# A gated two-attention kernel on 8 cores: the second attention as one row of 1232 keys, its norm split

## What was changed

The sixteen heads' scores lie in one row of 16 x 77 = 1232 columns. They are computed in four parts (heads 0-3, 4-8, 9-13, 14-15), each in its own bank. In the last three parts VectorE subtracts the minimum and ScalarE takes one exponential of the whole part. The row is turned in ten blocks of 128 that cut across heads; a block covers at most three heads, and is weighed against values that are picked out for its rows by products with a shifted identity and masked by `spans`. All blocks add into one bank, and one reciprocal and one multiplication divide all heads. The second norm is split: Wq is centred early, once; the residual itself is turned and projected, and the product is then multiplied by the deviations' reciprocals, which a product broadcasts along columns, and gets its bias. The expert norm subtracts the mean and turns at once, and multiplies afterwards.

```diff
+PARTS = ((0, 4), (4, 9), (9, 14), (14, 16))
+KEY_BLOCKS = ((0, 1), (2, 3, 4), (5, 6, 7), (8, 9))
...
-WARM = {"start": 9, "keys": 7, "drain": 2, "second_norm": 11,
-        "second_queries": 1, "expert_norm": 9, "expert_tokens": 2}
+WARM = {"start": 9, "keys": 7, "drain": 2, 
+        "expert_norm": 6, "expert_tokens": 2}
...
+def first_head(b):
+    return min(b * P // CTX, H - 3)
+def rows_of(b):
+    return min(P, H * CTX - b * P)
+def head_spans():
+    at = np.arange(P)[:, None, None] + P * np.arange(LAST_BLOCK + 1)[None, :, None]
+    heads = np.array([first_head(b) for b in range(LAST_BLOCK + 1)])[None, :, None] + np.arange(3)[None, None, :]
+    return (at // CTX == heads).astype(np.float32).reshape(P, -1)
...
+        row_min_c = sb("row_min_c", [P, H])
+        rsum_c = sb("rsum_c", [P, H])
+        probs_c = head_keys_a[:].rearrange("p a h c -> p (a h c)")
+        key_of = values_a[:].rearrange("c h d -> c (h d)")[:, 0:CTX + P]
+        flat_values = keys_t[:].rearrange("p e h n -> p (e h n)")[:, 0:27 * (LAST_BLOCK + 1)].rearrange("p (b j d) -> p b j d", j=3, d=HC + 1)
+        late_probs_t, early_probs_t = (tile[:].rearrange("p e h n -> p (e h) n") for tile in (probs, probs_t))
...
+        TURNED, WEIGHED = (QK, Y, T, S), QK + 1
...
+        def part_scores(g):
+            first, last = PARTS[g]
+            return ps[:, S + g, 0:(last - first) * CTX]
+        def part_probs(g):
+            first, last = PARTS[g]
+            return probs_c[:, first * CTX:last * CTX]
+        def turned_probs(b):
+            return early_probs_t[:, b] if b < 8 else late_probs_t[:, b - 8]
+        def turned_part(g):
+            n = len(KEY_BLOCKS[g])
+            tile, at = (early_probs_t, KEY_BLOCKS[g][0]) if g < 3 else (late_probs_t, 0)
+            return tile[:, at:at + n], ps[:, TURNED[g], 0:n * P].rearrange("p (b n) -> p b n", b=n)
...
-                pe.matmul(ps[:, PT, 0:CTX], wkv_a[:, at:at + P], ctx_t[:], start=True, stop=True).then_inc(kc_ps, 1)
+                pe.matmul(ps[:, PT, 0:CTX], wkv_a[:, at:at + P], ctx_t[:], start=True, stop=True)
+                landed(pe, "small")
+                landed(pe, "const")
+                pe.matmul(ps[:, PT, P:2 * P], center, wq_c, start=True, stop=True).then_inc(kc_ps, 1)
...
+            def deviations(i, bank):
+                pe.wait_ge(ln_rstd, i + 1)
+                pe.matmul(ps[:, bank, 0:P], rstd[:].to_broadcast([P, P]), ident, start=True, stop=True).then_inc(rd_ps, 1)
...
+            def second_attention():
+                heads = HC + 1
+                def pick_values(blocks):
+                    for b in blocks:
+                        at, first = b * P % CTX, first_head(b)
+                        mm = pe.matmul(ps[:, T, 3 * heads * b:3 * heads * (b + 1)], key_of[:, at:at + P], values_c[:, first:first + 3, :],
+                                       start=True, stop=True)
+                    return mm
+                def scores(g):
+                    first, last = PARTS[g]
+                    pe.matmul(part_scores(g), q_c[:], head_keys_c[:, first:last, :], start=True, stop=True).then_inc(cs_ps, 1)
+                def transpose_probs(g):
+                    pe.wait_ge(ce_sb, g + 1)
+                    for i, b in enumerate(KEY_BLOCKS[g]):
+                        tr = pe.transpose(ps[0:rows_of(b), TURNED[g], i * P:i * P + P], probs_c[:, b * P:b * P + rows_of(b)], ident)
+                    tr.then_inc(ct_ps, 1)
+                def weigh_values(g):
+                    pe.wait_ge(cc_sb[g], 1)
+                    for b in KEY_BLOCKS[g]:
+                        n, first = rows_of(b), first_head(b)
+                        mm = pe.matmul(ps[:, WEIGHED, heads * first:heads * (first + 3)], turned_probs(b)[0:n, :], flat_values[0:n, b],
+                                       start=False, stop=(b == LAST_BLOCK))
+                    return mm
+                pe.wait_ge(key_sb, 1)
+                pe.wait_ge(vc_sb, 1)
+                pick_values(range(0, 3))
+                pe.wait_ge(xt_sb, xt_done(LAST))
+                pe.matmul(ps[:, QK, 0:P], wq_c, x_t[:], start=True, stop=True).then_inc(t_ps, 1)
+                pick_values(range(3, 4))
+                deviations(LN_C, Y)
+                pe.matmul(ps[:, WEIGHED, 0:H * heads], warm16[:, 0:P], warm16[:, 0:H * heads], start=True, stop=False)
+                pick_values(range(4, 7))
+                pe.wait_ge(t_sb, 1)
+                pe.wait_ge(kch_sb, 1)
+                for g in range(4):
+                    scores(g)
+                pick_values(range(7, LAST_BLOCK + 1)).then_inc(cv_ps, 1)
+                transpose_probs(0)
+                transpose_probs(1)
+                pe.wait_ge(cv_sb, 1)
+                weigh_values(0)
+                weigh_values(1)
+                transpose_probs(2)
+                transpose_probs(3)
+                weigh_values(2)
+                keep_warm("drain", PV)
+                weigh_values(3).then_inc(cw_ps, 1)
+                keep_warm("drain", PV)
+                pe.wait_ge(ch_sb, 1)
+                pe.transpose(ps[:, S + 1, 0:P], heads_c[:], ident).then_inc(ht_ps, 1)
+                keep_warm("drain", PV)
+                pe.wait_ge(ht_sb, 1)
+                pe.matmul(ps[:, Y, 0:P], heads_t[:, 0, :], wo_c, start=True, stop=True).then_inc(y_ps, 1)
...
-            keep_warm("second_norm")
-            transpose_tokens(LAST, normed, ln_out, LN_C + 1)
-            attention(LAST)
+            transpose_tokens(LAST, resid, fy_sb, DEPTH)
+            second_attention()
             keep_warm("expert_norm")
-            transpose_tokens(LAST + 1, normed, ln_out, LN_E + 1)
+            transpose_tokens(LAST + 1, normed, ln_out, LN_E)
+            deviations(LN_E, T)
             keep_warm("expert_tokens", S)
-            pe.wait_ge(xt_sb, xt_done(LAST + 1))
+            pe.wait_ge(xe_sb, 1)
...
+                def exponent(g):
+                    if g > 0:
+                        act.wait_ge(cd_sb, g)
+                        act.activation(part_probs(g), part_probs(g), ACT.Exp, scale=-1.0).then_inc(ce_sb, 1)
+                        return
+                    act.wait_ge(cm_sb, 1)
+                    for h in range(PARTS[0][1]):
+                        ex = act.activation(probs_c[:, h * CTX:(h + 1) * CTX], ps[:, S, h * CTX:(h + 1) * CTX], ACT.Exp,
+                                            bias=row_min_c[:, h:h + 1], scale=-1.0)
+                    ex.then_inc(ce_sb, 1)
+                def copy_probs(g):
+                    act.wait_ge(ct_ps, g + 1)
+                    act.activation(*turned_part(g), ACT.Copy).then_inc(cc_sb[g], 1)
+                act.wait_ge(t_ps, G * LAST + 1)
+                act.activation(q_c[:], ps[:, QK, 0:P], ACT.Copy, scale=-HC ** -0.5).then_inc(qr_sb, 1)
+                exponent(0)
+                exponent(1)
+                copy_probs(0)
+                copy_probs(1)
+                exponent(2)
+                exponent(3)
+                copy_probs(3)
+                act.wait_ge(ht_ps, G * LAST + 1)
+                act.activation(heads_t[:, 0, :], ps[:, S + 1, 0:P], ACT.Copy).then_inc(ht_sb, 1)
...
+                for at in range(0, CTX + P, CTX):
+                    n = min(CTX, CTX + P - at)
+                    copied = pool.tensor_copy(key_of[:, at:at + n], ident[0:CTX, 0:n])
+                copied.then_inc(key_sb, 1)
...
+            def row_moments(i, src):
                 dve.bn_stats(stats[:, 0:2, :].rearrange("p a b -> p (a b)"), src[:]).then_inc(ln_stats, 1)
                 dve.wait_ge(ln_stats, stats_done(i))
                 dve.bn_aggr(moments[:], stats[:].rearrange("p a b -> p (a b)")).then_inc(ln_mom, 1)
+            def scale_queries():
+                dve.wait_ge(qr_sb, 1)
+                dve.wait_ge(rd_ps, DEPTH + 1)
+                dve.tensor_tensor(q_c[:], ps[:, Y, 0:P], q_c[:], ALU.mult).then_inc(qm_sb, 1)
+                dve.wait_ge(qm_sb, 1)
+                dve.tensor_scalar(q_c[:], q_c[:], bq_scaled[:], None, ALU.add).then_inc(t_sb, 1)
+            def scale_tokens():
+                dve.wait_ge(xt_sb, xt_done(LAST + 1))
+                dve.wait_ge(rd_ps, DEPTH + 2)
+                dve.tensor_tensor(x_t[:], ps[:, T, 0:P], x_t[:], ALU.mult).then_inc(xe_sb, 1)
...
+                def minimum(g):
+                    first, last = PARTS[g]
+                    dve.wait_ge(cs_ps, g + 1)
+                    dve.tensor_reduce(row_min_c[:, first:last], part_scores(g).rearrange("p (h k) -> p h k", k=CTX), AX.X, ALU.min)\
+                       .then_inc(cm_sb, 1)
+                def distance(g):
+                    first, last = PARTS[g]
+                    dve.wait_ge(cm_sb, g + 1)
+                    dve.tensor_tensor(part_probs(g).rearrange("p (h k) -> p h k", k=CTX), part_scores(g).rearrange("p (h k) -> p h k", k=CTX),
+                                      row_min_c[:, first:last].unsqueeze(2).to_broadcast([P, last - first, CTX]), ALU.subtract)\
```

(62 more changed lines are left out.)

4 lines of the change are left out of this document (1 added, 3 removed).

## The program it belongs to

```python
x = x + tanh(g_xattn[0]) * cross_attention(layernorm(x), ctx)        # 16 heads of 64
y = layernorm(x)
for l in range(6):                                                   # local layers
    y = y + local_attention(y); y = y + gated_ffn(layernorm(y))
x = x + tanh(g_ffn[0]) * y
n = layernorm(x)                                                     # the second attention
q = (n @ Wq + bq).reshape(128, 16, 8); k = (ctx @ Wk + bk).reshape(77, 16, 8)
v = (ctx @ Wv + bv).reshape(77, 16, 8)
s = einsum('nhd,mhd->hnm', q, k) / sqrt(8)
x = x + tanh(g_xattn[1]) * (einsum('hnm,mhd->nhd', softmax(s), v).reshape(128, 128) @ Wo + bo)
x = x + tanh(g_ffn[1]) * top2_of_8_experts(layernorm(x))             # all eight are computed
```

## Baseline

| what | value |
|---|---|
| three timed runs, median (lowest to highest) | 237.47 us (236.89 to 239.66) |
| profiled execution: time, span of its slowest core (core 4) | 238.02 us, 236.1 us |
| spans of cores 0 to 7 | 233.5, 233.4, 234.0, 234.4, 236.1, 234.8, 234.5, 234.5 us |
| mean granted TensorE clock, cores 0 to 7 | 0.999, 1.000, 1.000, 0.999, 0.992, 1.000, 1.000, 1.000 |
| busy share, core 4: PE, PEld, DVE, ACT, POOL | 96%, 78%, 67%, 66%, 38% |
| core 4, 196 to 200 us: PE, DVE, ACT busy; granted clock | 2.92, 0.96, 1.96 us; 0.78 |
| core 4, 200 to 204 us: PE, DVE, ACT busy; granted clock | 4.00, 1.91, 2.87 us; 0.79 |
| core 4, 204 to 207 us: PE, DVE, ACT busy; granted clock | 3.00, 1.64, 1.96 us; 1.00 |

### Profiler output for the unedited kernel

How to read it: one execution, slowest core, us unless ns; L and a number is a source line. 1 busy time by engine, 2 the same in 40 slices (tenths; PEclk the granted TensorE clock), 3 DMA queues, 4 the chain that set the end, 5 groups by cost and what they waited for, 6 DMA issues and landing times.

```text
span 236.1 us, 4706 instructions; the slowest of 8 cores (233.4 to 236.1 us)
## 1 busy us (share of the span) xinstructions
PE 227.9 (96%) x1524; PEld 184.7 (78%) x1524; DVE 159.1 (67%) x557; ACT 155.6 (66%) x510; POOL 89.3 (38%) x111
## 2 busy tenths in 40 slices
PE   7999999999999999999999999999999997999996
PEld 3698657898589967799578985889768975959995
DVE  2276499847996489944998479964899552535442
ACT  2375479856996589955999469975899564733221
POOL 5009199044960079300990039700693010000000
PEclk9999999999999999999999999999999997999999
DMA  5999999999780003400071000800000000000000
GB/s 130 201 225 326 279 393 311 304 347 332 275 276 38 0 0 105 166 3 0 0 217 54 0 0 9 260 2 4 0 0 0 4 0 0 3 0 3 0 3 11
DMA packets 6153, 25.26 MB, mean 107 GB/s; under 512 B 860, under 2 KB 2204, under 8 KB 5490
## 3 DMA queue, kind: packets, MB, share of 16 engines
q1 hardware_dynamic: 5618, 24.36, 33.3%
q10 hardware_dynamic: 512, 0.61, 0.9%
HBM read 24.90 MB, written 0.07 MB: 106 GB/s over the span
## 4 chain that ended last, share of the span: by engine, by line
PE 61%; DVE 17%; ACT 11%; issue 9%; POOLq 0%; POOL 0%; DVEq 0%
PE ps L768 8%; PE ps L736 6%; PE ps L883 6%; PE ps L803 5%; ACT probs L995 4%; DVE sumsq L1201 4%; PE ps L747 4%; DVE rot_cos L1181 4%; PE ps L830 4%; DVE rot_sin L1194 4%; PE ps L893 3%; PE ps L779 3%; PE ps L613 3%; DVE turned L1209 3%; PE ps L825 2%
## 5 line engine op out<-in xcount | busy, mean ns | idle before, releaser
L1096 POOL TENSOR_TENSOR rnorm<-sumsq,minus_half 128x4 f32<-128x4 f32 x48 | 49.0, 1024 | 30.5 <-DVE sumsq L1201 30.4
L995 ACT ACTIVATE probs<-ps,row_min 128x128 f32<-128x128 f32 (+1 forms) x128 | 37.4, 358 | 3.1 <-DVE row_min L1247 2.7
L1080 POOL TENSOR_TENSOR rstd<-moments,minus_half 128x1 f32<-128x1 f32 x10 | 5.6, 556 | 77.0 <-DVE moments L1288 53.8
L736 PE MATMUL ps<-keys_t,queries_t 128*128 128x256 f32 x96 | 29.8, 393 | 0.5
L1247 DVE TENSOR_REDUCE row_min<-ps 128x2 f32<-128x256 f32 (+1 forms) x64 | 24.9, 394 | 5.5 <-PE ps L736 5.5
L768 PE MATMUL ps<-values,probs_t 128*128 128x65 f32 x192 | 26.5, 268 | 0.0
L1084 POOL TENSOR_TENSOR rot_cos<-rot_cos,rot_sin 128x256 f32<-128x256 f32 x36 | 26.4, 734 | 0.0
L768 PEld LDWEIGHTS ps<-values,probs_t 128*128 128x128 f32 x192 | 24.7, 192 | 1.9 <-ACT probs_t L1000 1.1
L747 PE MATMUL ps<-const,probs 128*128 128x128 f32 (+1 forms) x128 | 25.5, 284 | 0.2
L678 PE MATMUL ps<-wqkv,x_shift_t 128*128 128x256 f32 x96 | 24.6, 390 | 0.8 <-ACT probs L995 0.3
L1000 ACT ACTIVATE probs_t<-ps 128x256 f32<-128x256 f32 (+1 forms) x55 | 20.3, 383 | 4.9 <-PE ps L747 4.1
(11 more groups left out here) (167 smaller groups left out, 468.4 us busy)
## 6 DMA issues: line engine op xcount, KB each, us to landing
wqkv<-in_wqkv SPq DMA_DIRECT2D x5, 1536.0 KB, 28.7
wqkv<-in_experts SPq DMA_DIRECT2D x8, 768.0 KB, 6.8
wo_w<-in_wo_w SPq DMA_DIRECT2D x6, 853.0 KB, 19.6
wqkv<-in_wqkv SPq DMA_DIRECT2D x2, 512.0 KB, 12.5
w_full<-in_w_full SPq DMA_DIRECT2D x6, 128.0 KB, 26.4
row<-in_row SPq DMA_DIRECT2D x1, 578.0 KB, 11.3
wkv_a<-in_wkv_a SPq DMA_DIRECT2D x4, 128.0 KB, 5.4
wqo_a<-in_wqo_a ACTq DMA_DIRECT2D x2, 256.0 KB, 6.0
```

The source lines that it names most:

```text
L736: pe.matmul(ps[:, bank(blk, "scores", g), 0:GH * keys], left, right, start=not 0 < blk < LAST, stop=True)\
L995: act.activation(probs[:, n % DEEP, h, 0:keys], found, ACT.Exp, bias=row_min[:, n % DEEP, h:h + 1], scale=-1.0).then_inc(p_sb, 1)
L1096: pool.tensor_tensor(rnorm[:, m % DEEP], sumsq[:, m % DEEP], minus_half[:], ALU.pow).then_inc(rn_sb, 1)
```

## Measured

The edit cost 7.7% of the run time.

The kernel after took 256.32 us (median of four runs, 254.92 to 261.83), against 237.18 us before beside it (236.58 to 239.66): a ratio of 1.077, 95% interval 1.064 to 1.091. The profiled execution took 254.92 us with a span of 253.1 us. The clock records must be read before this time is: every one of the six recorded executions had at least one pair of neighbouring cores (one had all four pairs) at a mean granted clock of 0.83 to 0.88, and those pairs ended at 251 to 260 us.

What follows compares the result with a forecast made beforehand. TensorE was taken to bound the kernel (96% busy). Front 0.95 and middle 1.1 us less, division 0.15 wider, expert norm 0.15 back, centring 0.2 more: net 1.9 off 236.7, some 234.8; with clock falls 235.2 us, range 233.2 to 237.4.

Steps and rivals of the forecast that it cites:

- The front of the second attention: Residual add to first scores, residual projected while the deviation is worked out: about 2.85 us instead of 3.8, 0.95 less.
- Its middle: Second attention, first scores to last reciprocal: 8.3 us, 1.1 less than the about 9.4 at full clock.
- The division 0.15 us wider: Division of the heads in the second attention: claimed to widen by 0.15 us.
- the split expert norm 0.15 back: Norm ahead of the experts, split in the change: claimed to give about 0.15 us back.
- The early centring product: Extra product early in the kernel that centres Wq: claimed to cost about 0.2 us.
- A halved clock "in some runs": TensorE clock falling in some runs: claimed to move the time from some 234.8 to 235.2 us.
- the prediction's base: Undisturbed run of the kernel before: profiled 238.0 us less 1.3 for its clock fall, so 236.7 us.
- The strongest way to end slower: Clock falls on every core, low into the experts, costing two to three times 1.3 us; VectorE's queue takes the gain: 239.5.

## Afterwards

### Why the prediction was wrong

The measured 256.32 us comes from a low TensorE clock on pairs of cores, and the same program ran without it in 18 of 22 later executions. In the profiled execution cores 4 and 5 were granted 0.81 of full clock, between the two levels of 1.2 and 2.4 GHz, from 32.3 and 32.6 us to about 192 us; a local layer took 31.36 us on them instead of 27.63, and they ended at 253.1 and 252.2 us while three cores beside them ended at 232.3. All six executions of that session had such a pair. In two later sessions, on two chips, the same program took 237.48 and 237.88 us, with such a pair in one of ten and three of twelve executions. What brings it on isn't settled. It came with the early centring product left out (one of twelve), and in the unchanged kernel before (one of 24 in one session, 68 in all), so neither the product nor the new second attention is needed. In the later sessions it came in 6 of 57 executions of kernels with the new second attention and in 1 of 88 of those without, and in the first session in all six of the kernel after and, by their times, in none of the four of the kernel before. So a chip or a time at which any kernel falls doesn't explain the first session by itself. That is a hint that the new form meets the fall more often, not a proof: the executions of a session need not be independent. No run showed a way for a late part to act at 32 us; whether the end of one execution bears on the clock of the next wasn't tested.

Nor were busy cores enough by themselves: TensorE was busy for 96% of the span on each of the eight cores in the profiled execution of the kernel before, which showed no low pair in 67 of 68 timed executions.

Point by point:

- **The front of the second attention: 0.95 us less, first scores 2.85 us after the residual addition.** Right: 3.81 us before, 2.86 after.
- **Its middle: 8.3 us from the scores to the last reciprocal, instead of 9.4.** Right in size: 8.15 instead of 9.37. ScalarE's exponentials kept it busy for 2.3 us instead of 3.9, and the new differences cost VectorE 1.4 us and the mask 0.4; a difference of 385 columns took 0.56 us for an estimate of 0.55, and VectorE's queue of minima, differences and mask 3.8 us for some 4. That the wider exponentials and the ten blocks in place of sixteen outweigh these is the prediction's account; no run took the parts one by one.
- **The division 0.15 us wider, the split expert norm 0.15 back.** Both near: from the last reciprocal to the expert norm's power 2.85 us instead of 2.65, and from there to the end of the span 26.0 instead of 26.2. The whole second attention, from its norm's power to the expert norm's, took 12.86 to 12.88 us instead of 14.84 on every core that kept its clock, 1.96 us less for a forecast of 1.9.
- **The early centring product, which multiplies Wq by the centring matrix once: 0.2 us.** The term was mis-sized: the interval that holds it, up to the norm inside the first local layer, took 25.61 us instead of 25.06, and 25.64 us with the product alone added to the kernel before. It stands between the products for the later keys and values, right ahead of the layer's projections; from the start of the one to the start of the other TensorE took 0.28 us before and 0.79 after. Put behind the first layer it cost 0.17. So the net gain is 1.6 us instead of 1.9: from the norm ahead of the first local layer to the end core 0, at full clock, took 207.8 us after and 209.4 before.
- **A halved clock "in some runs", worth 0.4 us on the median.** Mis-sized too. When the same kernel was run again in two later sessions, eight of nine executions without the 0.81 level had, each time, a core at a mean clock of 0.985 or 0.986; in the two traced executions the five cores with such a mean were at half clock for some 7 us of the second attention, and it took 15.08 to 15.14 us instead of 12.87. The slowest core sets the time, so one core of eight is enough: in each session 237.5 us (median), and 235.5 and 236.2 us in the one execution without such a core. This is why the clean gain isn't seen even where no pair falls, though cores at full clock ended at 232.8 and 232.7 us (median of each session) against 234.2 before. The kernel before had a core under 0.988 in 18 of 68 executions; those in which every core kept its clock took 236.8 to 237.0 us (median of each session), against the prediction's base of 236.7. With five more padding products in TensorE's waits none of the eight cores of the profiled execution halved there, and the stretch stayed at 12.87 us; the time was 239.35 us all the same. In that execution the last store took 1.1 to 1.4 us longer on four cores and a fifth began late and ended last; what held the others isn't known. So that this cure works is not shown.
- **The strongest way to end slower: a clock that falls on every core in the second attention and stays low into the experts, 239.5 us.** This is the step that failed, together with the small clock term just above: they were all that the prediction had on the clock. It looked for a fall where TensorE waits and at half clock. The fall that decided came while TensorE was busy, at another level, on pairs of cores, and lasted from the first local layer into the sixth. The prediction had no term for it, and its range had no room.

### What to carry to other kernels

Look at each core's mean clock before reading a difference: two cores at 0.88 among others at 1.00 mean that the time says little of the change, and the same program should be run again, at another time and on another chip. Compare by intervals between like instructions on cores at full clock; they repeated within 0.05 us here (12.87, 14.84, 27.63 us) where the times of this one program spread by 31 us (235.5 to 266.8). With eight cores, a 2 us gain in each is lost as soon as one core in eight pays 2 us for its clock: in the later sessions 16 of the 18 executions of the kernel after without a low pair had a core at 0.985 or 0.986, whose clock cost it 2.1 to 2.3 us in the traced ones. So a stretch that is made shorter by letting TensorE wait has to be counted with the chance of that.

### What the runs showed of the hardware

- A granted level of 0.81 for TensorE on pairs of cores (0 and 1, 2 and 3, 4 and 5, 6 and 7), beginning at 32.3 us and ending near 192 us in the one trace that has it; mean clocks under 0.93 never came on one core of a pair alone. A float32 product of 256 columns took 444 ns instead of 392 (13% more) and a local layer 31.36 us instead of 27.63. In one untraced execution the mean of two cores was 0.811 over the whole span.
- How often it comes differs by chip or by time, for one and the same program: six of six, one of ten, three of twelve.
- Eight cores don't start alike: the norm ahead of the first local layer began between 23.9 and 26.3 us on 71 of 72 profiled cores, and at 28.29 us on one whose TensorE waited 2.8 us for a transfer of weights from memory and then ran at half clock. That core ended 1.8 us or more behind the others of its execution.
- A store of 64 KB landed 1.5 or 1.6 us after its issue on 68 of 72 profiled cores, and after 2.6 to 2.9 us on four of the padded kernel, where a transfer of instructions landed in between.
